# A two-layer graph network on one core: gate sums carried as a 65th column per head, one pipeline between the layers, skip rows mixed from PSUM, own rows kept turned

## The chip, the cores and the metric

One core of one Trainium2 chip. The metric is the device time of one launch in microseconds, lower is better. The engines are TensorE (PE in the profile, its weight loads PEld), VectorE (DVE), ScalarE (ACT), GpSimd (POOL) and SyncE (SP); SP and ACT also issue plain DMAs and POOL issues the indirect gathers.

## The reference

3125 nodes of 256 features (25 tiles of 128 nodes), 53125 edges sorted by destination (416 tiles of 128 edges, padded). Two layers, each with a layer norm and relu in front and a residual behind:

```python
h = relu(layernorm(x))
q, k, v, skip = h@Wq.T+bq, h@Wk.T+bk, h@Wv.T+bv, h@Wskip.T+bskip      # 4 heads of 64
e = (q[src] * k[dst]).sum(per head) / 8 ; ex = exp(e - segment_max(e, dst))
rst = segment_sum(ex * v[src], dst) / segment_sum(ex, dst)
g = sigmoid(concat([skip, rst, skip - rst]) @ Wgate.T + bgate)       # one number per node
rst = layernorm(g*skip + (1-g)*rst) * ln_w + ln_b ; x = x + prelu(rst, prelu_a)
h = relu(layernorm(x))
h_neigh = segment_sum(h[src]*edge_weight, dst) / max(degree, 1)
out = x + concat([h_neigh, h]) @ W.T + b
```

## The kernel before, in words

All is fp32. The kernel is written by hand in raw engine programs with semaphores: each of four blocks gives every engine its own list of instructions in program order, and a barrier stands between blocks. A "step" is one pair of an edge tile and a node tile that it touches; there are 440 steps.

**Block 1, projections (0 to about 125 us).** Per node tile T PE turns the normalised rows (`turn_h`), which ACT copies over `xs[:, T, :]`, so that from here on `xs` holds the turned rows; then PE multiplies by `wT` into two banks: q and v (512 columns) and k with one column for the skip part of the gate (257 columns). DVE adds the biases (L558 for q and v, L561 for k, L562 for the gate column `zs`), and SP stores q and v as rows of 2048 B in `qv_tab` in DRAM (L264). Between the first twelve tiles DVE and PE build the tables of steps (`read_edges`, `staircase`, `select`, ...). `turn_gate` (L539) makes the gate's weights.

**Block 2, edges of the first layer (125 to 717 us).** For each of the 440 steps POOL gathers 128 rows of 2048 B from `qv_tab` into `ring` (L658, 36 slots); a gather into a slot waits for the sum of the step 36 earlier. PE spreads k over the edges (L767), DVE multiplies (L875) and reduces (L882) to scores, the running maximum and the exponential follow, ACT scales v (four instructions of 64 columns a step, L719), PE sums by a one-hot matrix (`sum_v`, L781, 261 columns: 256 sums, 4 denominators, the degree), seven groups of four steps behind the scores, and DVE adds to `acc` (L956). `kx` holds k and is loaded with x again at the end of the block.

**Block 3, the middle (717 to 839 us).** PE multiplies all 25 tiles by Wskip and adds the bias with one more matmul (1 row of ones by `bsk`, L1247, fp32), ACT copies each to `xs` (L1207). In the meantime DVE, per group of 6, 6, 6, 5 and 2 tiles, divides `acc` by the denominators (L1080), takes the dot product of each tile with the gate vector (L1082), and after ACT's exponential finishes the gate (L1089 to L1091); ACT scales `acc` by one minus the gate (L1168). Then a second loop over the same groups: `mix` (L1113), statistics, layer norm, weights, prelu, residual on `kx` (`onto_x`), statistics again, then ACT normalises (`h2_rows`), PE turns the rows (`turn_rows`), ACT copies them to a ring `hT` of three, PE multiplies by the first half of W (`multiply_rows`), ACT (6 pairs of tiles) or DVE (7 pairs) copies y to `acc`, SP stores it to `y_tab`.

**Block 4, edges of the second layer (839 to 1346 us).** Each of the 416 edge tiles needs 128 rows of y (1024 B). POOL gathers 383 of them by indirect DMA into `y_ring` (L1346, 38 slots); every twelfth (`EVERY = 12`, 33 tiles, `BY_PE`) is picked by PE instead with 25 one-hot matmuls of 512 columns over `y_parts` (L1442), whose one-hots ACT builds in two instructions per five tiles (L1380, L1381) from the source indices that SP loads and DVE offsets (L1480). PE sums each step (L1463), DVE adds it to `kx` (L1514). Every 17 steps PE also turns a tile of `xs` (`turn_own`, L1421), ACT copies it to `ownT` (L1395), and PE multiplies it by the second half of W with the bias in a fp32 matmul (`multiply_own`, L1429, L1430). ACT issues the stores of the output at the end.

Of the kernel before, what the change touches and what calls it, by code (L numbers as in the profile page):

```python
# [25 lines left out]
P = 128  # L26
# [3 lines left out]
def gnn_kernel(nc, x, src, dst, edge_weight, Wq, bq, Wk, bk, Wv, bv, Wskip, bskip, Wgate, bgate,  # L30
# [25 lines left out]
    DEN = D  # L56
    DEG = D + HEADS
    AW = D + 8
# [5 lines left out]
    qv_tab = nc.dram_tensor("qv_tab", (NT * P, 2 * D), F32, kind="Internal").ap()  # L64
    y_tab = nc.dram_tensor("y_tab", (NT * P, D), F32, kind="Internal").ap()

    with ExitStack() as ctx:
# [15 lines left out]
        bsk = sb("bsk", [1, D])  # L83
        gate_w = sb("gate_w", [P, D])
# [7 lines left out]
        e_place = sb("e_place", [1, STEPS], I32)  # L92
        e_count = sb("e_count", [1, STEPS], I32)
# [50 lines left out]
        KW = D + 1  # L144
        wT = pj("wT", [P, 2, 2 * D + KW])
        skip_off = pj("skip_off", [P, 1])
        bias = pj("bias", [P, 4 * D])

# [29 lines left out]
        sel = tb("sel", [ER, EC, STEPS])  # L178
        pcol_i = tb("pcol_i", [P, 1], I32)
# [5 lines left out]
        qv_out = tb("qv_out", [P, 2, 2 * D])  # L185
        dot = tb("dot1", [P, 3, D])
        gate_u = tb("gate_u", [P, D])

# [32 lines left out]
        with nc.Block() as block:  # L221
# [16 lines left out]
            def _(sp):  # L238
# [21 lines left out]
                sp.dma_start(bsk[:, :], bskip.unsqueeze(0)).then_inc(small_in, 16)  # L260
# [8 lines left out]
                sp.wait_ge(small_in, 48)  # L269
# [159 lines left out]
            def _(dve):  # L429
# [38 lines left out]
                def read_edges():  # L468
# [7 lines left out]
                    V.tensor_tensor(e_start[:, :, 0], e_dst[:, :, 0], prev_f[:, :], ALU.not_equal)  # L476
                    f(V.tensor_tensor(gate_w[:, :], gate[:, D:2 * D], gate[:, 2 * D:3 * D], ALU.subtract))
# [61 lines left out]
                def turn_gate():  # L539
                    dve.wait_ge(gate_in, 16)  # L540
                    f(V.tensor_tensor(gate_u[:, :], gate[:, 0:D], gate[:, 2 * D:3 * D], ALU.add))
# [4 lines left out]
                    last.then_inc(gate_turned, 1)  # L546
                    dve.wait_ge(bias_in, 64)
                    f(V.scalar_tensor_tensor(dot[:, 2, :], bias[:, 3 * D:4 * D], 1.0, gate_u[:, :], ALU.mult, ALU.mult, accum_out=skip_off[:, 0:1]))

                turn_gate()  # L550

                def body(T, i, b, last):
# [15 lines left out]
                pairs(body, [read_edges, staircase, select, nothing, read_dst, read_src, read_wgt, read_starts, read_reach, read_rows, read_turned_src])  # L568
# [16 lines left out]
        RW = 2 * D + 8  # L585
        EX = 2 * D
# [51 lines left out]
        with nc.Block() as block:  # L638
# [32 lines left out]
            def _(act):  # L671
# [39 lines left out]
                def scale_v(g, u):  # L711
# [5 lines left out]
                    for h in range(HEADS):  # L717
                        part = one_step(r, D + h * DH, D + (h + 1) * DH)
# [140 lines left out]
            def _(dve):  # L859
# [74 lines left out]
                def fade_open(c, tile):  # L934
                    dve.wait_ge(fade_spread, c)
                    dve.wait_ge(sums_added, c * U)
                    a = acc[:, bass.ds(tile, 1), 0:D].rearrange("p o (h d) -> p (o h) d", h=HEADS)
                    V.scalar_tensor_tensor(a, fade_X.unsqueeze(2).to_broadcast([P, HEADS, DH]), 1.0, a, ALU.add, ALU.mult).then_inc(faded, 1)
# [4 lines left out]
                def scale_late(g, u):  # L943
# [3 lines left out]
                    v_rows = one_step(r, D, 2 * D).rearrange("p (h d) -> p h d", h=HEADS)  # L947
                    V.tensor_tensor(v_rows, v_rows, one_step(r, EX, EX + HEADS).unsqueeze(2).to_broadcast([P, HEADS, DH]), ALU.mult).then_inc(scaled_late, 1)

# [87 lines left out]
        b1s = sb("b1s", [1, D])  # L1037
# [3 lines left out]
        dot = tb("dot2", [P, 6, D])  # L1041
        zc = tb("zc", [P, NT])
# [3 lines left out]
        hT = tb("hT2", [P, 3, 2, 2, P])  # L1046
        BOUNDS = [0, 6, 12, 18, 23, NT]
# [6 lines left out]
        BY_DVE = FIRST[LAST - 2]  # L1054

        with nc.Block() as block:  # L1056
            w1_in, vecs_in, w1_turned, w1_copied = sem("w1_in"), sem("vecs_in"), sem("w1_turned"), sem("w1_copied")
            centered1, rooted1, centered2, rooted2 = sem("centered1"), sem("rooted1"), sem("centered2"), sem("rooted2")
            z_ready, e_ready, gate_ready, faded = sem("z_ready"), sem("e_ready"), sem("gate_ready"), sem("faded")
            norm1_ready, normed, affine_ready, relu_ready = sem("norm1_ready"), sem("normed"), sem("affine_ready"), sem("relu_ready")  # L1060
            norm2_ready, h2_ready, h2_turned, h2T_ready = sem("norm2_ready"), sem("h2_ready"), sem("h2_turned"), sem("h2T_ready")
            skip_done, skip_kept = sem("skip_done"), sem("skip_kept")
            y_done, y_kept, y_kept_late = sem("y_done"), sem("y_kept"), sem("y_kept_late")
            y_stored = sem("y_stored")

            def tile_of(t, T):
                return t[:, T, 0:D]

            def keep_y(eng, copy, k, lo, hi, kept):
                eng.wait_ge(y_done, k + 1)  # L1070
                copy(acc[:, lo:hi, 0:D], bank[3 + k % 3][:, 0:(hi - lo) * D].rearrange("p (n d) -> p n d", d=D)).then_inc(kept, 1)

            @block.vector
            def _(dve):
                f = Chain(dve, "between_chain").follow

                def gate_sum(g):
                    lo, hi = GROUPS[g]
                    rst = acc[:, lo:hi, 0:D].rearrange("p t (h d) -> p t h d", h=HEADS)
                    f(V.tensor_tensor(rst, rst, rden[:, lo:hi, :].unsqueeze(3).to_broadcast([P, hi - lo, HEADS, DH]), ALU.mult))  # L1080
                    for T in range(lo, hi):
# [56 lines left out]
                for g in range(LAST + 1):  # L1138
                    gate_sum(g)
                    if g >= 1:  # L1140
                        gate(g - 1)
# [410 lines left out]
```

## Time and profile before

| | us |
|---|---|
| median of 3 runs | 1377.7 (1337.96, 1377.7, 1381.11) |
| the profiled execution, its own time | 1347.56 |
| its span | 1345.7 |
| busy: PE, DVE, ACT, POOL | 1165.7, 1069.0, 889.7, 815.1 |
| mean granted TensorE clock | 0.957 of full |

The three runs lie at two levels, 1338 and about 1380; the profiled execution is near the lower one. The span is the first to the last instruction. How to read it: the shares of busy time are means over four blocks with different limits, so each block is read by itself, by the stretches of time given above. For a stretch the profile gives the busy time of each engine; for a line it gives the duration of its instructions, how long its engine sat idle in front of them and what ended that idle time. A gap called "issue" is one in which the engine waited for nothing that the profile shows.

### The profile page before, as it was taken

The numbers are of one execution on the slowest core, as the hardware profiler recorded it, in microseconds if no ns is written. First come the engines' busy times: TensorE is split into PE (matmuls) and PEld (weight loads), VectorE is DVE, ScalarE is ACT, GpSimd is POOL, SyncE is SP. The second block draws the span as 40 slices with busy tenths as digits, with TensorE's granted clock in tenths as the row PEclk, the third lists the DMA queues.
The fourth block names the chain that finished last, engine by engine and source line by source line (L and its number), as shares of the span: only waits on it lengthen the run. The fifth ranks groups of instructions, "written<-read, shape, count | busy, mean of one in ns | idle before, by whom it ended". The sixth has DMA issues, their size and how long they took to land. (4 is left out here: it accounts for less than half of the span.)

```text
span 1345.7 us, 22219 instructions
## 1 busy us (share of the span) xinstructions
PE 1165.7 (87%) x5153; PEld 870.3 (65%) x5153; DVE 1069.0 (79%) x2596; ACT 889.7 (66%) x2652; POOL 815.1 (61%) x857
## 2 busy tenths in 40 slices
PE   5887799999999999999989627799999999989986
PEld 3444577777777777777755325477777777767763
DVE  4554689999999999999987596767777777777676
ACT  2121499899899899899892556466666666666540
POOL 3002777777777777777730000877777777777774
PEclk8898799999999999999999869799999999999998
DMA  7113777777777777777760002333333333333335
GB/s 196 39 70 106 209 202 207 206 208 209 205 206 206 208 209 207 206 209 205 208 193 24 0 9 90 90 106 110 109 110 109 104 110 110 106 110 108 110 107 168
DMA packets 78562, 192.02 MB, mean 143 GB/s; under 512 B 15683, under 2 KB 34276, under 8 KB 78438
## 3 DMA queue, kind: packets, MB, share of 16 engines
q0 software_dynamic: 54096, 166.24, 42.9%
q1 hardware_dynamic: 20832, 21.15, 4.9%
q10 hardware_dynamic: 3510, 3.20, 0.7%
q8 instruction: 50, 0.82, 0.3%
q14 instruction: 74, 0.61, 0.1%
HBM read 177.50 MB, written 13.03 MB: 142 GB/s over the span
## 5 line engine op out<-in xcount | busy, mean ns | idle before, releaser
L658 POOL DMA_INDIRECT ring<-qv_tab,v_src x440 | 426.9, 970 | 242.3 <-POOLq L221 108.5
L1346 POOL DMA_INDIRECT y_ring<-y_tab,e_idx x383 | 377.3, 985 | 270.1 <-POOLq L1056 153.7
L719 ACT ACTIVATE ring<-ring 128x64 f32<-128x64 f32 x1720 | 430.0, 334 | 0.0
L1514 DVE SCALAR_TENSOR_TENSOR kx<-bank,rdeg,kx 128x256 f32 x440 | 212.6, 483 | 117.0 <-PE bank L1463 109.5
L767 PE MATMUL bank<-kx,hotT 128*128 x880 | 240.8, 399 | 41.6 <-ACT hotT L676 41.6
L1463 PE MATMUL bank<-y_ring,hot 128*128 x880 | 241.8, 395 | 37.8 <-SPq L1369 19.4
L781 PE MATMUL bank<-ring,hot 128*128 128x261 f32 x880 | 257.0, 391 | 3.0 <-DVE acc L956 2.7
L1442 PE MATMUL bank<-y_parts,src_hot 128*128 128x512 f32 x825 | 247.9, 430 | 11.2 <-ACT src_hot L1381 10.9
L767 PEld LDWEIGHTS bank<-kx,hotT 128*128 128x128 f32 x880 | 164.2, 195 | 97.2 <-issue 76.7
L1463 PEld LDWEIGHTS bank<-y_ring,hot 128*128 128x128 f32 x880 | 162.6, 193 | 88.7 <-issue 64.1
L956 DVE TENSOR_TENSOR acc<-acc,bank 128x261 f32 x440 | 183.7, 418 | 10.6 <-PE bank L781 6.7
L1442 PEld LDWEIGHTS bank<-y_parts,src_hot 128*128 128x128 f32 x825 | 154.7, 190 | 48.6 <-ACT src_hot L1381 19.2
L1380 ACT ACTIVATE src_hot<-src_off,piece_id 128x640 fp32r<-128x640 f32 x165 | 136.6, 828 | 68.7 <-PE bank L1442 58.4
L781 PEld LDWEIGHTS bank<-ring,hot 128*128 128x128 f32 x880 | 151.6, 191 | 31.3 <-issue 8.8
L875 DVE TENSOR_TENSOR ring<-ring,bank 128x512 f32<-128x512 f32 x220 | 148.0, 679 | 15.5 <-DMA ring<-qv_tab,v_src 8.1
L1474 DVE TENSOR_SCALAR hot<-iota_f,v_loc,v_wgt 128x128 f32<-128x128 f32 x440 | 157.5, 361 | 1.2 <-issue 1.2
L1381 ACT ACTIVATE src_hot<-src_hot,ones 128x640 fp32r<-128x640 f32 x165 | 137.0, 830 | 5.4
L882 DVE TENSOR_REDUCE score<-ring 128x16 f32<-128x1024 f32 x110 | 133.2, 1211 | 0.8
L676 ACT COPY hotT<-bank 128x512 f32<-128x512 f32 x110 | 63.3, 575 | 82.0 <-PE bank L756 82.0
L866 DVE TENSOR_TENSOR hot<-iota_f,v_loc 128x512 f32<-128x512 f32 x110 | 74.9, 682 | 0.0
L756 PE MATMUL bank<-ident,hot 128*128 128x128 f32 x440 | 67.8, 278 | 7.7 <-DVE hot L866 7.7
L423 PE MATMUL bank<-wT,xs 128*128 128x512 f32 (+1 forms) x200 | 70.5, 497 | 0.0
(244 smaller groups left out, 988.9 us busy)
## 6 DMA issues: line engine op xcount, KB each, us to landing
ring<-qv_tab,v_src POOLq DMA_INDIRECT x440, 3.7
qv_tab<-qv_out SPq DMA_DIRECT2D x25, 256.0 KB, 2.0
y_ring<-y_tab,e_idx POOLq DMA_INDIRECT x383, 2.8
y_tab<-acc SPq DMA_DIRECT2D x12, 256.0 KB, 2.2
out_dram<-kx ACTq DMA_DIRECT2D x24, 128.0 KB
xs<-in_x_dram SPq DMA_DIRECT2D x4, 640.0 KB, 14.3
kx<-in_x_dram SPq DMA_DIRECT2D x4, 640.0 KB
src_i<-in_src_dram SPq DMA_DIRECT2D x33, 64.0 KB, 2.9
```

Of the source, the lines that this page charges most:

```text
L658: pool.indirect_dma_start(one_step(r, 0, 2 * D), None, qv_tab, bass.IndirectOffsetOnAxis(ap=v_src[:, r:r + 1], axis=0)).then_inc(got[r % R ...
L719: A.activation(part, part, ACT.Copy, scale=one_step(r, EX + h, EX + h + 1)).then_inc(scaled, 1)
L767: mm = T_.matmul(spread_bank[n % 3][:, (u % 2) * D:(u % 2 + 1) * D], hotT[:, g % 2, u, :], kx[:, bass.ds(tiles[(g * Q + u) % U], 1), :], s ...
L781: T_.matmul(sum_bank[r % 3][:, 0:DEG + 1], hot_of(r), one_step(r, D, D + DEG + 1), start=True, stop=True).then_inc(sums_done, 1)
L875: V.tensor_tensor(qs, qs, spread_bank[n % 3][:, :].rearrange("p (u d) -> p u d", u=2), ALU.mult).then_inc(qk_used, 1)
L956: V.tensor_tensor(a, a, sum_bank[r % 3][:, 0:DEG + 1], ALU.add).then_inc(sums_added, 1)
L1346: pool.indirect_dma_start(y_ring[:, e % RH, :], None, y_tab, bass.IndirectOffsetOnAxis(ap=e_idx[:, e:e + 1], axis=0)).then_inc(y_got[e % R ...
L1381: A.activation(src_hot[:, n % 2, :, :], src_hot[:, n % 2, :, :], ACT.Relu, bias=ones[:, 0:1], scale=-1.0).then_inc(src_hot_ready, 1)
L1442: last = T_.matmul(bank[5][:, 0:2 * D], src_hot[:, n % 2, j, :], y_parts[:, T, :], start=(T == 0), stop=(T == NT - 1))
L1463: T_.matmul(bank[r % SB][:, 0:D], hot[:, r % HR, :], y_ring[:, bass.ds(places[r % LOADED], 1), :], start=True, stop=True).then_inc(sums_do ...
L1474: V.tensor_scalar(hot[:, r % HR, :], iota_f[:, 0:P], v_loc[:, r:r + 1], v_wgt[:, r:r + 1], ALU.is_equal, ALU.mult).then_inc(hot_ready, 1)
L1514: V.scalar_tensor_tensor(row, bank[r % SB][:, 0:D], rdeg[:, bass.ds(tiles[r % U], 1)], row, ALU.mult, ALU.add).then_inc(sums_added, 1)
```

## The change

It adds a column to every head of v, so that the dot product of v with the gate vector is summed along with v; it merges the two loops of the middle into one; it keeps the turned rows of the second layer in `xs`; and it changes constants of the last block.

- **Block 1.** `turn_gate` also makes `gate_w` products: four columns of `wT` (Wv times the gate vector, per head) and four offsets `gate_off`. The second matmul of a tile has 261 columns for 257. DVE writes `qv_out` in three instructions (q; v into heads of 65; the four gate columns, which come from the second bank), and only the third allows the store. Rows of `qv_tab` are 516 numbers, 2064 B, for 512. The gate's offset now waits for the bias vectors before PE gets `gate_turned`. A new `split_biases` at tile 11 makes each of two bias vectors a sum of three bf16 rows (eight small DVE instructions, each waiting for the one before); SP loads these with one more DMA. `e_place` and `e_count` are U16.
- **Block 2.** A gather moves 2064 B a row, ACT scales 65 columns, `sum_v` has 265 columns, `add_sum` too.
- **Block 3.** The gate of all 25 tiles is made at the start from the carried column: no dot products. Each group is divided and scaled by one minus the gate in one instruction (`weigh`), `mix` reads the skip rows in PSUM (three banks, two tiles each) and writes `xs`; ACT's copies of skip rows and its scaling by one minus the gate are gone. The bias of a skip row is a bf16 matmul of three rows. `skip_rows(g + 1)` stands ahead of `turn_rows(g - 2)` and `multiply_rows(g - 2)` in PE's order. The turned rows are copied back over `xs` (no `hT`). Groups are 6, 6, 6, 4, 3 tiles; ACT copies 9 pairs of y, DVE 4.
- **Block 4.** No `turn_own` and no copy to `ownT`, since `xs` holds turned rows; the bias is a bf16 matmul. `EVERY = 11`: 36 tiles picked by PE, 380 gathered.

```diff
-    DEN = D
+    HW = DH + 1
+    VW = HEADS * HW
+    ROW = D + VW
+    DEN = VW
...
-    qv_tab = nc.dram_tensor("qv_tab", (NT * P, 2 * D), F32, kind="Internal").ap()
+    qv_tab = nc.dram_tensor("qv_tab", (NT * P, ROW), F32, kind="Internal").ap()
...
+                def split_biases():
+                    dve.wait_ge(small_in, 64)
+                    f(V.tensor_copy(bias_piece[:, 0, :, :], bias_in3[:, :, :]))
+                    f(V.tensor_tensor(bias_rest[:, 0, :, :], bias_in3[:, :, :], bias_piece[:, 0, :, :], ALU.subtract))
...
                     dve.wait_ge(rows_stored[b], i * 16 + 16)
-                    V.tensor_tensor(qv_out[:, b, :], bank[2 + 2 * b][:, :], bias[:, 0:2 * D], ALU.add).then_inc(rows_ready, 1)
+                    V.tensor_tensor(qv_out[:, b, 0:D], bank[2 + 2 * b][:, 0:D], bias[:, 0:D], ALU.add)
+                    V.tensor_tensor(qv_out[:, b, D:ROW].rearrange("p (h w) -> p h w", h=HEADS)[:, :, 0:DH],
...
                     dve.wait_ge(proj_done, T * 2 + 2)
+                    V.tensor_tensor(qv_out[:, b, D:ROW].rearrange("p (h w) -> p h w", h=HEADS)[:, :, DH],
+                                    bank[3 + 2 * b][:, D + 1:D + 1 + HEADS], gate_off[:, :], ALU.add).then_inc(rows_ready, 1)
...
-                    pool.indirect_dma_start(one_step(r, 0, 2 * D), None, qv_tab,
+                    pool.indirect_dma_start(one_step(r, 0, ROW), None, qv_tab,
...
-        BOUNDS = [0, 6, 12, 18, 23, NT]
+        BOUNDS = [0, 6, 12, 18, 22, NT]
...
-        BY_DVE = FIRST[LAST - 2]
+        BY_DVE = FIRST[LAST - 1]
...
                 def mix(g):
                     lo, hi = GROUPS[g]
+                    dve.wait_ge(weighed, g + 1)
                     for T in range(lo, hi):
-                        dve.wait_ge(skip_kept, T + 1)
-                        dve.wait_ge(faded, T + 1)
-                        last = V.scalar_tensor_tensor(tile_of(acc, T), tile_of(xs, T), zz[:, T:T + 1], tile_of(acc, T), ALU.mult, ALU.add)
+                        dve.wait_ge(skip_done, min(T // 2 * 2 + 2, NT))
+                        last = V.scalar_tensor_tensor(xs[:, T, :].rearrange("p (h d) -> p h d", h=HEADS),
+                                                      skip_at(T).rearrange("p (h d) -> p h d", h=HEADS), t_b[:, T:T + 1],
...
+                gates()
+                weigh(0)
+                for g in range(LAST + 2):
+                    if g <= LAST:
+                        mix(g)
+                    if g >= 2:
+                        norm_of(g - 2, rooted2, norm2_ready)
+                    if g <= LAST:
+                        center_of(xs, g, centered1)
...
                     if g >= 1:
                         affine(g - 1)
+                    if g <= LAST:
+                        norm_of(g, rooted1, norm1_ready)
+                    if g < LAST:
+                        weigh(g + 1)
                     if g >= 1:
                         onto_x(g - 1)
...
+                for g in range(LAST + 3):
+                    if g < LAST:
+                        skip_rows(g + 1)
+                    if g >= 2:
+                        turn_rows(g - 2)
+                        multiply_rows(g - 2)
...
-        EVERY = 12
+        EVERY = 11
...
-                    if at == 4 and T < NT:
-                        turn_own(T)
...
-                    T_.matmul(bank[7][:, 0:D], ones[0:1, :], b1s[0:1, :], start=False, stop=True).then_inc(own_done, 1)
+                    T_.matmul(bank[7][:, 0:D], ones_b[:, :], bias_parts[:, 1, :], start=False, stop=True).then_inc(own_done, 1)
```

## Rows read from the trace of the kernel before

**Rows 1.** The head of the profile's page: the span.

```profile
span 1345.7 us, 22219 instructions
```

**Rows 2.** Busy time by stretch: stretch, length, engines' busy, clock, DMA share, GB/s.

```profile
300.00:685.00 385.00, 358.29 (x1799) 279.24 (x1800) 368.28 (x786) 349.77 (x1439) 292.96 (x303) 1.00 0.72 207
...
717.00:760.00 43.00, 42.71 (x156) 24.88 (x157) 23.50 (x86) 16.67 (x49) 0.00 (x0) 1.00 0.06 19
760.00:793.00 33.00, 0.48 (x5) 0.24 (x3) 31.41 (x83) 19.08 (x37) 0.00 (x0) 0.57 0.00 0
793.00:840.00 47.00, 33.75 (x150) 27.64 (x150) 34.63 (x88) 29.54 (x59) 0.08 (x1) 0.86 0.21 70
...
860.00:1320.00 460.00, 427.70 (x1837) 333.74 (x1838) 342.47 (x909) 282.17 (x382) 350.18 (x361) 1.00 0.38 108
```

**Rows 3.** Line 658, first layer's gathers: ns min/median/max, start range, idle before, landing.

```profile
L658 POOL DMA_INDIRECT ring<-qv_tab,v_src x440: 942/946/1464, 125.5 to 685.3; - x147
...
  issue: 83.5, 274
  PE bank L781: 50.4, 165
...
DMA to landing us min/median/max: 3.4/3.7/5.6
```

**Rows 4.** Line 1346, the second layer's gathers, the same view.

```profile
L1346 POOL DMA_INDIRECT y_ring<-y_tab,e_idx x383: 942/946/2737, 839.9 to 1332.7; - x192
...
  issue: 78.9, 259
...
DMA to landing us min/median/max: 2.6/2.8/5.5
```

**Rows 5.** DMA queue of the gathers, 300 to 400 us: packets, MB, share.

```profile
q0 software_dynamic: 6256, 20.51, 71.1%
```

**Rows 6.** Groups of the middle, 717 to 840 us: busy, mean ns, idle before.

```profile
L1082 DVE SCALAR_TENSOR_TENSOR dot<-acc,gate_w 128x256 f32<-128x256 f32 x25 | 9.0, 420 | 0.2
...
L1080 DVE TENSOR_TENSOR acc<-acc,rden 128x1536 f32<-128x1536 f32 (+2 forms) x5 | 7.4, 1486 | 0.0
...
L1082 DVE DVE_READ_ACCUMULATOR dot<-acc,gate_w 128x1 f32 x25 | 2.0, 80 | 0.0
...
L1173 ACT ACT_TABLE_LOAD x1 | 1.3, 1283 | 0.0
...
L1089 DVE TENSOR_SCALAR zz<-zz 128x6 f32<-128x6 f32 (+2 forms) x5 | 0.8, 164 | 18.5 <-ACT zz L1209 18.5
```

**Rows 7.** PE's timeline in the skip multiply, 723 to 728 us: start, length.

```profile
724.00 1.13 PE L1246 MATMUL bank<-wskT,xs 128*128 128x256 f32 x4
725.06 0.69 PE L1247 MATMUL bank<-bsk,ones 1*128 1x256 f32 x2
725.69 1.13 PE L1246 MATMUL bank<-wskT,xs 128*128 128x256 f32 x4
```

**Rows 8.** Timelines of the middle: one group's cycle on DVE, and the end.

```profile
778.96 2.43 DVE L1113 SCALAR_TENSOR_TENSOR acc<-xs,zz,acc 128x256 f32<-128x256 f32 x6
...
794.20 0.46 DVE L1113 SCALAR_TENSOR_TENSOR acc<-xs,zz,acc 128x256 f32<-128x256 f32 x1
...
836.12 0.69 DVE L1071 COPY acc<-bank 128x512 f32<-128x512 f32 x1 [1.30 <-PE bank L1278]
...
839.92 0.94 POOL L1346 DMA_INDIRECT y_ring<-y_tab,e_idx  x1 [153.71 <-POOLq L1056]
```

**Rows 9.** DVE's timeline in the projections, 84 to 126 us.

```profile
95.87 0.69 DVE L558 TENSOR_TENSOR qv_out<-bank,bias 128x512 f32<-128x512 f32 x1 [1.39 <-PE bank L423]
```

**Rows 10.** The second layer: groups of the picks; timeline of one stretched gather.

```profile
L1442 PE MATMUL bank<-y_parts,src_hot 128*128 128x512 f32 x825 | 247.9, 430 | 11.2 <-ACT src_hot L1381 10.9
...
1178.39 0.82 DVE L1480 TENSOR_TENSOR src_off<-src_i,node_id 128x640 f32<-128x640 int32 x1 [0.62 <-DMA src_i<-in_src_dram]
...
1178.64 1.40 POOL L1346 DMA_INDIRECT y_ring<-y_tab,e_idx  x1 [0.30 <-issue]
```

More of the change, by code:

```diff
@@ L567, in body @@
                         variance(T // NB + 1)
-                pairs(body, [read_edges, staircase, select, nothing, read_dst, read_src, read_wgt, read_starts, read_reach, read_rows, read_turned_src])
+                pairs(body, [read_edges, staircase, select, nothing, read_dst, read_src, read_wgt, read_starts, read_reach, read_rows, read_turned_src, split_biases])
         def load_node_tiles(eng, i):
@@ L1075, in _ @@
                 f = Chain(dve, "between_chain").follow
[L1077 to L1081, printed above, removed]
-                        last = V.scalar_tensor_tensor(dot[:, T - lo, :], tile_of(acc, T), 1.0, gate_w[:, :], ALU.mult, ALU.mult, accum_out=zz[:, T:T + 1])
-                    f(last)
-                    V.scalar_tensor_tensor(zz[:, lo:hi], zz[:, lo:hi], bg[:, 0:1], zs[:, lo:hi], ALU.add, ALU.add).then_inc(z_ready, 1)
@@ L1130, in onto_x @@
                     center_of(kx, g, centered2)
-                V.memset(eps[:, :], 1e-5)
-                V.tensor_scalar(one_less[:, :], pa[:, :], -1.0, 1.0, ALU.mult, ALU.add)
-                V.tensor_scalar(rdeg[:, :], acc[:, :, DEG], 1.0, None, ALU.max)
-                f(V.tensor_scalar(rden[:, :, :], acc[:, :, DEN:DEN + HEADS], 1e-30, None, ALU.max))
-                V.reciprocal(rdeg[:, :], rdeg[:, :])
-                f(V.reciprocal(rden[:, :, :], rden[:, :, :]))
[L1138 to L1141, printed above, removed]
@@ L1142, in _, with weigh @@
-                for g in range(LAST + 1):
-                    mix(g)
-                    if g == 0:
-                        gate(LAST)
-                        dve.wait_ge(vecs_in, 48)
+                def weigh(g):
+                    lo, hi = GROUPS[g]
+                    sums = by_head(acc, lo, hi)[:, :, :, 0:DH]
+                    V.tensor_tensor(sums, sums, rden[:, lo:hi, :].unsqueeze(3).to_broadcast([P, hi - lo, HEADS, DH]), ALU.mult).then_inc(weighed, 1)
+                gates()
+                weigh(0)
@@ L1152, in _ @@
                     if g >= 1:
                         onto_x(g - 1)
[L1154 to L1156 removed]
                 norm_of(LAST, rooted2, norm2_ready)
                 for k in range(BY_DVE, FIRST[LAST + 1]):
[L1159 to L1160 removed]
+                    keep_y(dve, V.tensor_copy, k, y_kept_late)
             @block.scalar
@@ L1163, in _ @@
             def _(act):
-                def fade_rows(g):
-                    lo, hi = GROUPS[g]
-                    act.wait_ge(gate_ready, g + 1)
-                    for T in range(lo, hi):
-                        A.activation(tile_of(acc, T), tile_of(acc, T), ACT.Copy, scale=zc[:, T:T + 1]).then_inc(faded, 1)
                 def root(g, centered, rooted):
@@ L1219, in _ @@
                     norm_rows(g)
-                    if g == 0:
-                        for k in range(2):
-                            act.wait_ge(w1_turned, k + 1)
-                            A.copy(w1T[:, 2 * k:2 * k + 2, :], bank[6 + k][:, :].rearrange("p (k d) -> p k d", k=2)).then_inc(w1_copied, 1)
                     if g >= 3:
-                        keeps(g - 3, 1)
+                        keeps(g - 3)
                     if g >= 2:
-                        h2_rows(g - 2)
                         copies(g - 2)
@@ L1230, in _ @@
                         root(g - 1, centered2, rooted2)
-                    if g < LAST:
-                        root(g + 1, centered1, rooted1)
                 relu_rows(LAST)
@@ L1237, in _ @@
                 h2_rows(LAST)
+                keeps(LAST - 2)
                 copies(LAST)
@@ L1335, in gnn_kernel @@
             src_in = [sem("pe_src_in0"), sem("pe_src_in1")]
-            own_turned, own_copied, own_done, own_added = [sem("own_" + n) for n in "turned copied done added".split()]
+            own_done, own_added = [sem("own_" + n) for n in "done added".split()]
             @block.gpsimd
```

225 lines of the change are left out of this document (111 added, 114 removed).

## The prediction

> **What bounds the kernel now.** I read the span first [rows 1], then the busy times by stretch, because the four blocks have different limits [rows 2], then the line that runs through each block without a pause. In the steady part of the first layer PE, DVE and ACT are busy 93, 96 and 91% and POOL only 76% [rows 2], and yet POOL sets the pace: its 440 gathers last 0.946 us at the median, and the idle time ahead of them, 83.5 + 50.4 = 133.9 us over 439 gaps, is 0.305 us each, whatever its end is put down to [rows 3]. Busy time and gaps together (0.970 x 440 = 427, plus 134) make 561 us, which is the whole time from the first gather at 125.5 to the end of the last at 686.2. POOL never waits there; a gather costs 1.25 us and some are stretched. The second layer reads the same way: 383 gathers between 839.9 and 1333.6, 0.946 us at the median, gaps of 78.9/259 = 0.305 us [rows 4]; that is 1.289 us a gather, stretches included. PE is at 93% there [rows 2] and has a little slack. A stretch is seen in [rows 10]: a gather issued 0.25 us into a DVE operation with two operands in SBUF takes 1.40 us.
>
> Between the two layers POOL has nothing to do. The middle, from 717.3 to the first gather of the second layer at 839.92 [rows 8], costs 122.6 us and nothing lies beside it. It has two halves. In the first, PE is busy 42.7 of 43 us and DVE only 23.5: skip rows are multiplied at 725.69 - 724.00 = 1.69 us a tile [rows 7], and DVE's gates stand behind them through ACT's copies (18.5 us of waiting at L1089 [rows 6]). In the second, DVE is busy 31.4 of 33 us and PE idle, then DVE 34.6 of 47. DVE's work there is 89.5 us in all [rows 2].
>
> **The middle after the change.** From DVE's 89.5 us go the 25 dot products (9.0 + 2.0) and the small gate operations of five groups (four of some 0.8 to 1.1 us in all 25 tiles, 3.7 us; L1089 is one [rows 6]); three fewer copies of y, at 0.69 each less the shorter forms, give 1.7. Added are the gates of all tiles at once: about nine small operations at 0.16 to 0.25, 1.6 us. `weigh` is L1080 in other words (7.4 us stays, the stride of 65 changes no count), `mix` keeps its 2.43 us for six tiles [rows 8]. DVE's work becomes 74.7 us.
>
> Then the waits that are left, in order of time. ACT's square-root table load, 1.3 us [rows 6], and the root itself stand bare in group 0: 1.6. The skip rows of a tile cost 1.06 us (725.06 - 724.00) plus the new bias matmul, which no row shows; from above it costs the fp32 one's 0.63 (725.69 - 725.06), from below nothing; it makes one pass over 256 columns where two were made, so I take 0.2 and 1.25 us a tile. Group 0's six tiles are done at 717.3 + 7.5 = 724.8, when DVE, with 3.5 us of gates and 1.75 of `weigh`, has nearly reached the end of its `mix`: 0.4. Then PE turns W and waits for two copies of it, so group 1's skip rows end near 735, and DVE stands 1.5. In the last groups ACT's order (nine tiles of rows, three copies, then the root) holds `norm_of(3)` some 2.2. After `norm_of(4)` comes the tail: ACT turns to the last three tiles, PE cannot start the pairs 9 and 10 before ACT has copied pairs 6 and 7, which `keeps(LAST - 2)` does behind `h2_rows(LAST)`, then three tiles are turned, copied, multiplied and kept: 12 us, of which 2.7 are DVE's copies, so 9.6. Short pauses between dependent operations are 2 to 4. Sum: 74.7 + 1.6 + 0.4 + 1.5 + 2.2 + 9.6 + 3 = 93. From the last copy of y to the first gather it is 836.12 + 0.69 to 839.92 = 3.1 [rows 8]. So 96 us for 122.6: **26.5 saved**. PE must keep up: a cycle of six tiles takes DVE 794.20 - 778.96 = 15.2 now [rows 8] and 17.0 with `weigh`; PE has 7.5 us of skip rows and some 8 of turning and multiplying in it, and the third pair of a group waits for ACT's copy, so it just fits. Bounds: 33 saved if the tail and the start hide, 19 if each cycle is 1.5 us longer.
>
> **Block 1.** PE's four more columns are nothing. DVE's tile takes 0.3 us more, and it sits idle 1.39 us a tile in the steady part [rows 9]: covered, but where PE waits for a table of DVE's (about five times) the four gate columns are 0.2 late each, 1 us, and the last store leaves 0.4 later. `turn_gate` waits for the biases; DVE then waits for the edges anyway. `split_biases` puts eight dependent operations on 512 numbers in front of tile 12, not less than L1089's 0.16 each and not more than L558's 0.69: 1.3 to 5.5 us, taken as 4; PE runs one tile ahead, so some 1.5 come through. **+3**, between +1 and +6.
>
> **Block 2.** 440 gathers of 2064 B. No row has a row of this size. The nearest are 2048 B with 0.946 us and 1024 B with 0.946 us [rows 3, 4]: POOL's time doesn't depend on the bytes. So 0, and from below nothing either, since the number of rows is the same. The transfer itself is off the path as long as it is under 1.27 us: the 16 queues are 71.1% busy [rows 5], 0.90 us a gather; it binds from 42% more. More latency is covered less: 3.7 us at the median against 2.8 for half the bytes, so it grows by 0.01 with the size. PE and DVE each do four more of 261 columns, 0.01 us a step beside POOL. **+1** (from 0 to +5, since PE, DVE and ACT are all within some per cent of POOL's pace).
>
> The transfers do have a rule against them. In [rows 5] 20.51 MB are 78.2 gathers of 262 kB, with 80 packets each, 16 of which are small: 64 for 128 rows, two rows in 4096 B. By the Trainium skill (DMA: Bandwidth & Descriptors, SWDGE vs HWDGE vs iDMA) a packet should hold at most 4096 B; two rows of 2064 B would not fit, and a gather would take 128 packets. The same page (How a descriptor splits into AXI transactions) says that a read which doesn't start on a 256 B boundary fetches the bytes below it too; an estimate by that is some 7% more for rows at multiples of 2064 B, and the sum would stay. No row here shows such a row.
>
> **Block 4.** Three gathers fewer, 3 x 1.289 = 3.9 us off POOL's path; three more offsets by L1480 stretch a gather by up to 0.45 each [rows 10]. PE gets 75 more picks, 3 x 5 x 1.2 (five at 0.43 pipelined take less than their sum) = 17 us, and loses the turning and half the bias, 25 x 0.9 = 23: its slack doesn't shrink, and ACT's is large. **-2.6**, between -6 and +4.
>
> **Sum.** +3 + 1 - 26.5 - 2.6 = -25.1 against the profiled execution's own 1347.56: **1323 us** (1322.5), 1.9% less. The median of the runs, 1377.7, is 30 us above that execution, at the upper of their two levels; there the same sum gives 1353. I forecast 1323, at the profile's level, and let the range hold the other.
>
> **Rivals.** (a) *The wide gather costs POOL more*: this one ends slower. The place is L658: if a row that doesn't pair with the next makes POOL write more, each 0.01 us is 4.4 us. From 0.056 us (6%) the gain is gone, from 0.12 us (13%) the kernel is over 2% slower; 0.1 would give 1323 + 44 = 1367. For it: no row of 2064 B has been seen. Against: 64 or 32 packets a gather make no difference between [rows 3] and [rows 4]. 0.12. (b) *Transport*: the latency that a first-layer gather may gain before the ring of 36 slots closes is about 1 us; if unaligned rows take 2 us more, POOL waits about once in 20 steps, 22 times 1 us, and the gain shrinks to 3: 1345. The rule on 256 B boundaries speaks for it, the 71.1% against. 0.06. (c) *PE paces the middle*: the clock was at half level for part of 760 to 793, where PE idled (mean 0.57 [rows 2]); if gaps let it fall again, a tile of skip rows costs 2.5 us and the cycle is PE's, 3 us longer in four of them: 1337. 0.12. (d) *The picks at every eleventh tile* tighten the chain of index load, offset, one-hot and pick: each next offset comes one step sooner after the last one-hot of the one before; with 0.4 us lost in each of 36 rounds: 1338. 0.08.
>
> **How the numbers follow.** The likeliest case, as summed, has the remaining 0.62, and its own range is 1310 to 1334 by the terms' bounds, which don't all fall together. 2% (about what a measurement of this kernel can tell from no change) is 27 us from the profiled time; in the likeliest case a little under half the chance lies beyond it, with 0.10 more from an even better tail than the range's middle: faster 0.38. Slower needs most of (a), and the two levels of the runs: 0.11. The rest, 0.51, is within 2%. The range that leaves out 2 in 10 must hold the upper level's 1353 and the lower end of the likeliest case: 1303 to 1358.
>
> **What would show it.** Block 1 ends 3 us later; L658 keeps 0.946 and its gaps of 0.305, with 144 packets a gather if rows stopped pairing; block 2 lasts what it did; the middle is 96 us with DVE about 75 busy and the clock at 1.00; 380 gathers in the last block at about 1.29. It is wrong if L658's median has risen, if a gap "PE" above 0.305 us stands ahead of it, if PE's share in the middle is full, or if DVE waits in front of L1480.

## The result, and the profile after

| | before | after |
|---|---|---|
| median of the runs, us | 1362.27 (1337.96 to 1381.11) | 1503.79 (1500.29 to 1507.51) |
| ratio to before, 95% interval | | 1.120 (1.117 to 1.122) |
| the profiled execution: time / span, us | 1347.56 / 1345.7 | 1499.33 / 1497.4 |

The changed kernel is 12% slower; 1323 us had been forecast. The kernel before runs at two levels, near 1342 and 1379 us; the ratios compare with the lower one, and everything below is told from them and from the spans of profiled executions (1345.7 us is one near the lower level).

First the head of the changed kernel's page, then its busy times by stretch (stretch, length, PE, PEld, DVE, ACT and POOL busy, granted clock, DMA share, GB/s):

```profile
span 1497.4 us, 22075 instructions
PE 1199.7 (80%) x5128; PEld 896.3 (60%) x5128; DVE 1070.5 (71%) x2598; ACT 893.2 (60%) x2609; POOL 812.0 (54%) x854
```

```profile
300.00:685.00 385.00, 358.17 (x1791) 277.23 (x1791) 367.43 (x782) 348.57 (x1430) 293.41 (x301) 1.00 0.75 208
...
722.00:770.00 48.00, 35.34 (x132) 21.88 (x132) 43.84 (x105) 19.79 (x37) 0.00 (x0) 0.83 0.05 17
770.00:817.00 47.00, 34.01 (x153) 27.67 (x151) 33.36 (x85) 27.50 (x55) 0.00 (x0) 0.92 0.21 70
860.00:1320.00 460.00, 350.05 (x1370) 275.15 (x1370) 254.22 (x670) 229.78 (x298) 264.60 (x276) 0.87 0.30 83
```

Against [rows 2], the steady first layer is as it was and the middle is shorter. The second layer is where no engine is busy any more: in the same 460 us PE went from 427.7 to 350.1 and POOL from 350.2 to 264.6, and the clock from 1.00 to 0.87. The two gather lines, as [rows 3] and [rows 4] had them, give the blocks' borders:

```profile
L687 POOL DMA_INDIRECT ring<-qv_tab,v_src x440: 942/946/1475, 129.1 to 690.5; - x147
...
  issue: 84.7, 278
  PE bank L810: 49.0, 161
...
DMA to landing us min/median/max: 3.4/3.8/5.6
```

```profile
L1360 POOL DMA_INDIRECT y_ring<-y_tab,e_idx x380: 940/946/2737, 817.6 to 1456.3; - x190
...
  PE bank L1461: 196.1, 148
...
  issue: 71.1, 231
```

| stretch | before, us | after, us | difference |
|---|---|---|---|
| start to first gather | 125.5 | 129.1 | +3.6 |
| first to last gather of layer 1 | 559.8 | 561.4 | +1.6 |
| last gather of layer 1 to first of layer 2 | 154.6 | 127.1 | -27.5 |
| first gather of layer 2 to the end | 505.8 | 679.8 | +174.0 |

They add up to 151.7 us, the difference of the spans. A gather of layer 2 still costs POOL 0.946 us; what is new stands in front of it: 196.1 us of idle time end with L1461, the multiplication of a step, where the kernel before had 37.5. Of the 174.0 us, 145.9 lie between the first and the last gather and 28.1 behind the last. The next question is what L1461 waits for. PE's waits from 830 to 1490 us (in total, times, longest):

```profile
PE bank L1461 <- issue: 148.0, 20, 8.6
PE bank L1442 <- DVE y_ring L1490: 8.8, 25, 1.8
PE bank L1429 <- issue: 7.4, 1, 7.4
```

The waits end by "issue": no other engine and no DMA. There are 21, of 6.2 to 8.6 us and 7.4 on average, about 31 us apart. The loop has 440 steps, and its only part that comes every 20 steps is the reading of `e_place` and `e_count` into registers. Those reads belong to no busy time, but the view of one source line shows them. Here the two lines of the changed kernel (count: ns min/median/max, first and last start):

```profile
L1449 PEldq TENSOR_LOAD <-e_place x22: 4717/4726/4750, 817.1 to 1467.0; - x22
...
L1451 PEldq TENSOR_LOAD <-e_count x22: 4717/4718/5531, 821.9 to 1471.8; - x22
```

and the same two of the kernel before, with one line more that will matter:

```profile
L1449 PEldq TENSOR_LOAD <-e_place x22: 1355/1358/1367, 839.4 to 1319.8; - x22
...
L1451 PEldq TENSOR_LOAD <-e_count x22: 1353/1360/2087, 840.8 to 1321.2; - x22
...
L1403 ACTq TENSOR_LOAD <-tile_end x1: 5274/5274/5274, 1314.9 to 1314.9; - x1
```

Twenty 32-bit integers took 1.36 us, twenty 16-bit ones take 4.72. That is 22 x (4.726 + 4.718 - 1.358 - 1.360) = 148 us more in TensorE's instruction stream. The edit is the one of block 1 that I had only listed: `e_place` and `e_count` are U16. The last row shows that the trace of before already had the price: `tile_end` is a 16-bit table of 24 values, and its one read took 5.27 us, 0.22 us a value.

### The profile page after: what moved, and what is told of

Same layout as the page of the kernel before. It is cut to its first block and busy times, and to the rows that moved or that the text cites. A ratio compares the mean times of both kernels' runs of the same rounds, so it can differ in the third digit from the quotient of the medians.

```text
span 1497.4 us, 22075 instructions
## 1 busy us (share of the span) xinstructions
PE 1199.7 (80%) x5128; PEld 896.3 (60%) x5128; DVE 1070.5 (71%) x2598; ACT 893.2 (60%) x2609; POOL 812.0 (54%) x854
## 5 line engine op out<-in xcount | busy, mean ns | idle before, releaser
L1360 POOL DMA_INDIRECT y_ring<-y_tab,e_idx x380 | 372.4, 980 | 393.3 <-PE bank L1461 196.1
L748 ACT ACTIVATE ring<-ring 128x65 f32<-128x65 f32 x1720 | 431.6, 335 | 0.0
L1461 PE MATMUL bank<-y_ring,hot 128*128 x880 | 260.9, 422 | 164.9 <-issue 148.0
L1394 ACT ACTIVATE src_hot<-src_off,piece_id 128x640 fp32r<-128x640 f32 x180 | 149.4, 830 | 275.5 <-PE bank L1442 227.8
L1461 PEld LDWEIGHTS bank<-y_ring,hot 128*128 128x128 f32 x880 | 178.0, 210 | 216.4 <-issue 183.3
L1442 PE MATMUL bank<-y_parts,src_hot 128*128 128x512 f32 x900 | 289.6, 455 | 9.6 <-DVE y_ring L1490 8.8
L810 PE MATMUL bank<-ring,hot 128*128 128x265 f32 x880 | 260.0, 394 | 3.1 <-DVE acc L985 2.7
L1442 PEld LDWEIGHTS bank<-y_parts,src_hot 128*128 128x128 f32 x900 | 181.3, 204 | 56.8 <-issue 14.7
L985 DVE TENSOR_TENSOR acc<-acc,bank 128x265 f32 x440 | 185.5, 422 | 9.1 <-PE bank L810 4.5
L810 PEld LDWEIGHTS bank<-ring,hot 128*128 128x128 f32 x880 | 151.3, 190 | 31.8 <-issue 8.5
L1395 ACT ACTIVATE src_hot<-src_hot,ones 128x640 fp32r<-128x640 f32 x180 | 149.5, 830 | 5.9
L1472 DVE TENSOR_SCALAR hot<-iota_f,v_loc,v_wgt 128x128 f32<-128x128 f32 x440 | 151.8, 347 | 1.2 <-issue 1.2
```

Of the source, the lines that this page charges most:

```text
L748: A.activation(part, part, ACT.Copy, scale=one_step(r, EX + h, EX + h + 1)).then_inc(scaled, 1)
L810: T_.matmul(sum_bank[r % 3][:, 0:DEG + 1], hot_of(r), one_step(r, D, D + DEG + 1), start=True, stop=True).then_inc(sums_done, 1)
L985: V.tensor_tensor(a, a, sum_bank[r % 3][:, 0:DEG + 1], ALU.add).then_inc(sums_added, 1)
L1360: pool.indirect_dma_start(y_ring[:, e % RH, :], None, y_tab, bass.IndirectOffsetOnAxis(ap=e_idx[:, e:e + 1], axis=0)).then_inc(y_got[e % R ...
L1394: apart.follow(A.activation(src_hot[:, n % 2, :, :], src_off[:, :, :], ACT.Square, bias=piece_id[:, q:q + 1], scale=-1.0))
L1395: A.activation(src_hot[:, n % 2, :, :], src_hot[:, n % 2, :, :], ACT.Relu, bias=ones[:, 0:1], scale=-1.0).then_inc(src_hot_ready, 1)
```

## The experiments

**1 to 4: which part of the change does it.** Three differences lie in the last block: the tables' width, EVERY = 11, the turned own rows. Theory A is the register reads, theory B my rival (d), the picks at every eleventh tile. Each is undone alone in the changed kernel and made alone in the kernel before.

```diff
-        e_place = sb("e_place", [1, STEPS], U16)
-        e_count = sb("e_count", [1, STEPS], U16)
+        e_place = sb("e_place", [1, STEPS], I32)
+        e_count = sb("e_count", [1, STEPS], I32)
```

> The changed kernel with the two step tables e_place and e_count held as 32-bit integers again, and nothing else altered. Theory A (register reads): in the changed kernel TensorE's weight sequencer reads 20 values of each table 22 times, at 4.72 us a read where the kernel before took 1.36 us; 44 reads x 3.36 = 148 us. By A the reads fall back to about 1.36 us, the 20 waits of about 7.4 us in front of the step's multiplication go, and the time is 1504 - 148 = 1356 us if TensorE paces the last block at 11 tiles a pick, or down to 1320 us if GpSimd paces it as forecast. Theory B (picks at every eleventh tile tighten a chain): the reads are only where the wait is seen; the time stays at 1480 to 1504 us.

Measured: **1327.33 us** (1324.04 to 1330.8), ratio to before 0.989 (0.984 to 0.995), span 1322.1. The span is 175.3 us below that of the changed kernel.

```diff
-        EVERY = 11
+        EVERY = 12
```

> The changed kernel with EVERY = 12 again (33 picks in place of 36), the 16-bit tables kept. Theory A: the 44 reads of 4.72 us stay, only three picks of 25 multiplications go from TensorE (about 3 x 7.5 = 23 us of its work at most): 1480 to 1504 us. Theory B: the chain slackens and the last block returns to about 506 us: 1320 to 1340 us.

Measured: 1493.77 us, ratio 1.113 (1.106 to 1.119). The reads stay at 4.72 us, and about ten us are all that goes.

The kernel before with the first diff reversed (I32 to U16):

> The kernel before with only e_place and e_count held as 16-bit integers. Theory A: 44 reads grow by 3.36 us each, 148 us in all; TensorE had a few tens of us of slack in the last block, so the time rises by 100 to 148 us, to 1450 to 1510 us. Theory B: nothing changes, 1340 to 1380 us.

Measured: **1522.9 us**, ratio 1.134 (1.126 to 1.142), span 1521.0, again 175.3 us above the kernel without the 16-bit tables. The price is above the upper end that I gave to theory A.

The kernel before with EVERY = 11:

> The kernel before with only EVERY = 11 (36 picks, 380 gathers). Theory A: within 20 us of the kernel before on either side, 1340 to 1385 us; three gathers fewer are worth 3.9 us, three picks more cost TensorE up to 17 us. Theory B: the last block grows by about 170 us, to about 1510 us.

Measured: 1373.84 us (1356.46 to 1392.79), too wide for a ratio; the span of the profiled execution is 1355.9, 10 us above that of before. Theory A holds in all four, B in none: the two tables' width, done or undone alone, is 175 us in either kernel. Here are PE's waits in the first of them, in the stretch from 830 us to the end:

```profile
PE bank L1461 <- SPq L1383: 13.1, 8, 4.3
PE bank L1442 <- DVE y_ring L1490: 10.6, 27, 1.1
PE bank L1461 <- DVE hot L1472: 5.7, 6, 1.6
PE bank L1461 <- DVE kx L1512: 2.7, 4, 0.9
PE bank L1461 <- issue: 1.8, 1, 1.8
```

The stops of 7.4 us are gone, and POOL's line is back to the form of [rows 4]:

```profile
L1360 POOL DMA_INDIRECT y_ring<-y_tab,e_idx x380: 942/946/2738, 817.3 to 1303.4; - x190
...
  issue: 77.4, 254
  PE bank L1461: 38.1, 125
```

**Why 148 us of reads cost 175.** The pages' first lines tell. The 32-bit version:

```profile
PE 1163.5 (88%) x5128; PEld 871.5 (66%) x5128; DVE 1071.9 (81%) x2598; ACT 893.0 (68%) x2609; POOL 809.9 (61%) x854
```

PE does the same 5128 multiplications in 1163.5 us there and in 1199.7 in the changed kernel, 36.2 us more; its idle time is 1322.1 - 1163.5 = 158.6 against 297.7 us, 139.1 more. Together 175.3. In the last block alone the shares are 38.4 us of busy and 136.6 of idle time. So the stops themselves cost a little less than the reads, because work already handed over covers their beginning, and the rest is the clock. One stop in the changed kernel, PE's timeline (start, length) and then three stretches around it:

```profile
1077.74 1.21 PE L1461 MATMUL bank<-y_ring,hot 128*128 x2 [7.40 <-issue]
1078.39 2.69 PE L1442 MATMUL bank<-y_parts,src_hot 128*128 128x512 f32 x5
```

```profile
1067.00:1073.00 6.00, 3.34 (x15) 2.47 (x14) 4.41 (x12) 3.70 (x6) 4.50 (x5) 1.00 0.42 120
1078.00:1082.00 4.00, 4.00 (x12) 3.14 (x12) 0.74 (x2) 0.81 (x1) 0.94 (x1) 0.54 0.11 33
1085.00:1099.00 14.00, 13.73 (x62) 11.25 (x61) 11.39 (x31) 9.78 (x14) 10.49 (x11) 1.00 0.36 102
```

A piece of a pick, five multiplications, takes 2.69 us behind the stop, at a clock of 0.54 (the lower of the two levels, 1.2 GHz, for nearly all of the 4 us), and 1.51 us twenty microseconds later.

```profile
1098.34 1.51 PE L1442 MATMUL bank<-y_parts,src_hot 128*128 128x512 f32 x5
```

It is so behind every stop: in the 4 us that follow each of the 22 pairs of reads the granted clock is 0.50 to 0.55, and PE is busy for 80.4 of these 88 us. At the upper level that work would take 45 us by these two pieces (1.51 for 2.69), and 40 by the step's multiplications (four take 2.07 us behind several stops and 1.02 elsewhere). So an estimate for what the lower level costs is 35 to 40 us, the size of the 36.2 and 38.4.

**5 to 7: what a read costs.** Width could stand for the number of bytes, the number of tables or the number of reads. Both tables packed into one of 32 bits have the bytes of the two 16-bit ones:

```diff
-                    V.tensor_scalar(e_count[:, :], r_row[0:1, :], 1.0, None, ALU.add)
...
-                    V.scalar_tensor_tensor(e_place[:, :], rounds[:, :], float(-RH), r_row[0:1, :], ALU.mult, ALU.add)
+                    f(V.scalar_tensor_tensor(rounds[:, :], rounds[:, :], float(-RH), r_row[0:1, :], ALU.mult, ALU.add))
+                    f(V.scalar_tensor_tensor(rounds[:, :], rounds[:, :], 1024.0, r_row[0:1, :], ALU.mult, ALU.add))
+                    V.tensor_scalar(e_step[:, :], rounds[:, :], 1.0, None, ALU.add)
...
+                        _, steps = nc.values_load_multi_w_load_instructions(e_step[0:1, bass.ds(r, LOADED)], engines=[pe.engine],
...
-                        pe.wait_ge(landed, counts[r % LOADED + 1] & 1023)
+                        pe.wait_ge(landed, steps[r % LOADED + 1] & 1023)
...
-                    ... y_ring[:, bass.ds(places[r % LOADED], 1), :] ...
+                    ... y_ring[:, bass.ds(nc.s_assert_within(steps[r % LOADED] >> 10, ...), 1), :] ...
```

> The changed kernel with both step tables packed into one of 32 bits (count + 1024 x place, the same bytes as the two of 16 bits), read once for 20 steps; the place comes out of the register by a shift, the count by the mask that was there. Theory A (a read costs 4.72 us for 20 values of 16 bits and 1.36 us for 20 of 32): 22 reads of 1.36 us = 30 us stand in TensorE's queue, against 44 x 4.72 = 208 us in the changed kernel and 60 us with two 32-bit tables. If GpSimd paces the last block the 30 us saved against the two 32-bit tables are hidden, 1320 to 1330 us; if TensorE paces it, down to 1300 us. Theory A' (what costs is the number of bytes or of tables, not the width): the time stays above 1400 us.

Measured: 1326.91 us, ratio 0.987 (0.983 to 0.990). Its reads:

```profile
L1449 PEldq TENSOR_LOAD <-e_step x22: 1356/1362/1857, 822.2 to 1298.2; - x22
```

So neither the bytes nor a packed register is the trouble, and the 30 us saved against two 32-bit tables hardly show in the time. The spans tell where they went: the last block takes 500.7 us for 504.8, and the first gather, behind the two more dependent operations that do the packing, comes at 134.2 us for 128.2 (131.4 in the latest of the runs without the packing). Then only `e_place` in 32 bits:

> The changed kernel with only e_place held in 32 bits, e_count left in 16. Theory A: 22 reads of 4.72 us and 22 of 1.36 us, 74 us more than with both in 32 bits (1327 us). If each stall only adds, 1401 us; if the slack of TensorE in front of each takes some of it, down to 1370 us; if each also brings a stretch at the lower clock, as 175 us lost for 148 us of reads suggests, up to 1415 us.

Measured: 1422.36 us (1417.37 to 1428.46), ratio 1.056: 95 us above both in 32 bits for 74 us of reads, over the 1415 that I gave as its upper end. Its page has PE busy for 1205.5 us, 42.0 more than with both in 32 bits, but that execution was the slowest of the four; the kernel of experiment 8, with the same durations of reads, has 23.6 more. So half the extra reading brings between some 24 and 42 us of the lower clock, and whether that is less than the 36 of the whole these runs do not settle. And ten values a read, `e_place` in 32 bits, `e_count` in 16:

```diff
-    LOADED = 20
+    LOADED = 10
```

> The changed kernel with e_place in 32 bits, e_count in 16, and LOADED = 10, so that both tables are read ten values at a time, 44 reads each. Per value theory: a read of ten 16-bit values takes half of 4.72 us, 2.4 us, and one of ten 32-bit values about 0.7 to 1.0 us, and the whole stays near that of the kernel with LOADED = 20, 1385 to 1415 us. Per read theory: ten 16-bit values take 4.7 us again, 44 x 4.7 = 207 us stand in the queue, and the time is about 1500 us.

Measured: 1425.57 us, one run, over the 1385 to 1415 of the per value theory. Its reads:

```profile
L1449 PEldq TENSOR_LOAD <-e_place x44: 1072/1748/3368, 819.6 to 1404.9; - x44
...
L1451 PEldq TENSOR_LOAD <-e_count x44: 2388/2393/3851, 820.7 to 1407.4; - x44
```

Ten 16-bit values take 2.39 us and twenty took 4.72: 0.233 us for each further value, and next to nothing once per read. The per read theory is out. The 32-bit line was a surprise, and it explains at least part of the miss: the median of 1748 stands for no read. In the trace they alternate, 22 of 1.07 to 1.09 us and 22 of 2.40 us and more, and the second kind starts 40 bytes beyond a multiple of 80.

**8: is it the start address?** The 32-bit version again, with one table shifted by 4 bytes and the other by 16:

```diff
-        e_place = sb("e_place", [1, STEPS], I32)
-        e_count = sb("e_count", [1, STEPS], I32)
+        place_room = sb("place_room", [1, STEPS + 8], I32)
+        e_place = place_room[0:1, 1:1 + STEPS]
+        count_room = sb("count_room", [1, STEPS + 8], I32)
+        e_count = count_room[0:1, 4:4 + STEPS]
```

> The changed kernel with both step tables in 32 bits, but each a slice of a tile with some room in front: e_place begins one element (4 bytes) into its tile, e_count four elements (16 bytes). In the kernel with LOADED = 10 the reads of ten 32-bit values alternated between 1.08 us (those starting on a multiple of 80 bytes) and 2.41 us (those 40 bytes further), so two theories stand. Theory S (start address: a read of 32-bit values that does not start on a multiple of 16 bytes goes value by value, at the 0.24 us a value of the 16-bit ones): the 22 reads of e_place take 4.7 to 4.9 us, those of e_count stay at 1.36 us, and the time is that of the kernel with one 16-bit table, 1410 to 1430 us. Theory W (width alone counts, the 2.41 us have another cause, such as a read that follows a short one): both stay at 1.36 us and the time at 1327 us.

Measured: **1420.0 us** (1416.42 to 1424.61), ratio 1.057 (1.054 to 1.060), that of the kernel with one 16-bit table. Its reads:

```profile
L1451 PEldq TENSOR_LOAD <-place_room x22: 4745/4754/4763, 819.9 to 1387.2; - x22
...
L1453 PEldq TENSOR_LOAD <-count_room x22: 1358/1360/1380, 824.7 to 1392.0; - x22
```

Theory S holds. A 32-bit table that begins 4 bytes late takes 4.754/20 = 0.238 us a value, like a 16-bit one; 16 bytes late is no harm. Here PE is busy for 1187.1 us and idle for 227.4, 23.6 and 68.8 more than with both tables aligned. The clock falls less surely behind these shorter stops of some 3 to 5 us: in the 4 us behind the reads it was 1.00 in three of 22 cases and 0.50 to 0.64 in the others. The 16-bit tables were slow at every slice, whichever its offset.

**9: does it matter how the reads are dealt out?** The changed kernel with LOADED = 10:

> The changed kernel, both tables in 16 bits, with LOADED = 10: 88 reads of ten values in place of 44 of twenty. At the 2.39 us already seen for ten 16-bit values they take 88 x 2.39 = 210 us in TensorE's queue, as the 208 us of the changed kernel. Theory total (each us of reading is a us lost, however it is dealt out): 1500 us. Theory stall (work already handed to TensorE covers the first us or so of each stop, so two stops of 4.8 us cost less than one of 9.4): 1440 to 1480 us.

Measured: 1463.8 us (1462.99 to 1466.11), ratio 1.088 (1.086 to 1.090). The 88 reads of 2.39 us add up to the same 210 us, and yet it is 40 us faster than with 44 of 4.72. Theory stall holds: there are 22 stops more, and each has its beginning covered by work already handed over, about 2 us of it (9.44 us of reads leave 7.4 us of waiting). By the spans, 1464.1 against 1497.4, PE's idle time fell from 297.7 to 1464.1 - 1208.0 = 256.1 us, 41.6 less, and its busy time for the same multiplications rose by 8.3: the clock gives nothing back.

**10, 11: the picks, with the fault removed.** The 32-bit version with EVERY = 12:

> The changed kernel with both tables in 32 bits and EVERY = 12, so that of the changes in the last block only the turned own rows and their bias in halves are left. By the forecast's main term (three gathers fewer, 3 x 1.289 = 3.9 us) it is 4 us slower than with EVERY = 11, 1331 us; by the rival in which picks at every eleventh tile tighten the chain it is 15 us faster, 1312 us; by a price of 10 us for EVERY = 11, as the kernel before with EVERY = 11 would have it in its profiled run (1355.9 against 1345.7 us), 1317 us.

Measured: 1325.83 us, ratio 0.986 (0.982 to 0.991), the same as 1327.33 with EVERY = 11. All three expectations missed: neither the 4 us of three gathers nor a price. (With the 16-bit tables, where TensorE is late, the same edit had saved ten.) The traces show where the three gathers went. With 12, the gathers run from 819.2 to 1308.2 and the end comes 12.9 us after the last; with 11, from 817.3 to 1303.4, 2.9 us shorter, and the end comes 18.7 us after. What POOL saves is given back behind the last gather.

The packed version with EVERY = 10:

> The changed kernel with the packed 32-bit table and EVERY = 10: 39 picks and 377 gathers in place of 36 and 380. If GpSimd's gathers set the pace of the last block, three fewer at 1.289 us are worth 3.9 us against the packed kernel (1327 us): 1323 us. If with the short reads TensorE is already as near the bound, three picks more are three times some 7 us of multiplications of which only part finds room: 1327 to 1345 us. The idle time of GpSimd in front of its gathers tells which: gaps of 0.305 us throughout in the first case, longer ones in the second.

Measured: 1355.57 us (1348.58 to 1357.85), ratio 1.008 (1.005 to 1.012), 29 us slower than with 11 and over the forecast of its second case. In PE's waits from 820 us on, the pick now waits in front of its bank for the low half of the one before, 33.4 us where the packed kernel with 11 had 18.1:

```profile
PE bank L1442 <- DVE y_ring L1488: 33.4, 34, 1.6
```

The gathers take 498.4 us from the first to the last where they took 488.0, and most of the loss, 31.8 - 12.7 = 19 us, stands between the last gather and the end. EVERY = 11 in the kernel before has the same sign (30.2 us behind its last gather, 13.0 with 12): there TensorE also turns the own rows. Why the work behind the last gather grows is not shown.

## Why the prediction was wrong

- **Block 1, +3** (between +1 and +6): measured +3.6. Right, and the term is no sharper than that: the first gather came at 128.2 to 131.4 us in the other runs with this block unpacked, and at 124.9 to 125.5 in those with the block of before.
- **Block 2, +1** (0 to +5): measured +1.6, with a median of 0.946 us a gather and landings of 3.8 for 3.7 us. Right. The rival in which the rows stop pairing is out. The gathers' queue from 300 to 400 us (packets, MB, share), as [rows 5]:

```profile
q0 software_dynamic: 6225, 20.57, 74.4%
```

  One gather is 128 x 2064 B = 264 kB, so these are 77.9 gathers of 80 packets, as before: two rows still travel in one packet of 4128 B. The trace has 28160 packets of 4128 B in this queue, 64 for each of the 440 gathers. The Trainium skill (DMA: Bandwidth & Descriptors, SWDGE vs HWDGE vs iDMA) says that a packet is preferably of at most 4096 B. I had read that as a limit; here the measurement decides, and it says that 4128 go as well. The share rose from 71.1 to 74.4%, 4.6%, with 0.8% more bytes a row; the rest, 3.8%, is about half of the 7% that I estimated from the same page's rule on 256 B boundaries, and no run here shows whether that rule is its cause.
- **The middle, -26.5** (-33 to -19): measured -27.5, and -25.7 in the 32-bit version. Right, and by its own steps: from 722.4 to 817.6 it lasts 95 us where 96 was the sum, DVE is busy 43.84 + 33.36 = 77.2 for "about 75", and the skip rows cost a tile 1.24 us (722.75 to 723.99; the next takes 1.27) where I took 1.25, with the bias matmul in bf16 at 0.21:

```profile
723.78 0.28 PE L1262 MATMUL bank<-bias_parts,ones_b 3*128 3x256 bf16 x1
723.99 1.13 PE L1261 MATMUL bank<-wskT,xs 128*128 128x256 f32 x4
```

  One sign of mine failed: the clock did not stay at 1.00, it was 0.83 and 0.92. PE had room for that (69.4 us busy of 95), so rival (c) cost nothing. Its price was also mis-added: 3 us in four cycles make 1334.5, not 1337.
- **Block 4, -2.6** (-6 to +4): measured **+174.0**. This is the step that failed, and in it the half sentence "its slack doesn't shrink". I had summed TensorE's multiplications, 17 us more and 23 less, and nothing that its queue issues beside them. The steps' register reads were missing from the sum on both sides: 60 us in the kernel before, 208 us after. The conversion of `e_place` and `e_count` to U16 had no term of its own in any block. What the 174 us consist of: 148 us of longer reads, less what TensorE's backlog covers, plus 36 to 41 us of lower clock (PE's busy time in the block is 494.2 us, against 453.4 before and 455.9 in the 32-bit version, for the same 1905 multiplications). Without them the block measures 504.8 us against 505.8, -1.0, and the four differences of the 32-bit version (+2.7, +0.4, -25.7, -1.0) add up to -23.6 against the forecast -25.1; its median of 1327.33 us is 0.3% from 1323. The -1.0 is inside the range, but partly by luck. The -2.6 was to come from three gathers fewer, and the 32-bit version with EVERY = 12, which has them all, takes 501.9 us for this block, 2.9 less. So as far as single executions tell, the gain came from the turned rows and the bias, and the picks gave some of it back. They were also priced low: 3 x 5 x 1.2 is 18 and not 17, and PE is busy 1163.5 - 1144.4 = 19.1 us more for them.
- **Rival (a)**, the wide gather costs POOL more: no, 0.946 us again. **(b)**, transport: no. **(d)**, the picks at every eleventh tile: not at 11, where undoing it alone in the 32-bit version changes nothing, and at 10 there is a loss (+29 us), but in another wait than the rival's: 33.4 us for DVE's addition of the low half (L1488) and 2.3 us for the one-hots. Its price, 36 x 0.4 us, gives 1337 and not 1338.
- **The case that decided was none of the rivals.** The signs that I had listed for being wrong do include the one that came, a gap put down to PE above 0.305 us, but for L658; it came at the second layer's gathers.

What the trace of before would have told, had I looked: among its register reads are the two rows of 1.36 us for twenty 32-bit values and one of 5.27 us for 24 16-bit ones. From the last, 0.22 x 20 = 4.4 us a read, 44 x (4.4 - 1.36) = 134 us, and the sum would have been some 1456 us. A price for a near case stands in the Trainium skill too (Runtime: NRT & Kernel Launch, Instruction fetch mechanics): the register loads that the runtime puts in, which read from HBM, cost about 200 ns a register, even in bulk. These tables lie in SBUF. Carried over to them, an estimate by that page is 4 us for every read of twenty, of either width, and the change would have cost nothing; the traces come near it for 16-bit and shifted tables (0.233 to 0.238 us a value) and disagree for 32-bit ones at multiples of 16 bytes (twenty in 1.36 us).

## What to carry to other kernels

A change of a table's element type is an edit of every instruction that reads it, register reads included; list the readers, and look each up in the trace by its line, since register reads count as busy time of no engine and no group shows them. Keep tables that a sequencer reads in 32 bits and start every slice on a multiple of 16 bytes; where room is short, pack two small fields into one 32-bit value and take them apart in the register, which cost the bytes of the 16-bit tables and none of the time of their reads here (22 of 1.36 us). When waits end by "issue" at a fixed distance, divide that distance by the length of a loop's step and look for what comes once in so many steps.

## What the hardware showed that I had not expected

- A register read of 32-bit values at a multiple of 16 bytes takes 1.07 to 1.09 us for ten and 1.36 us for twenty; of 16-bit values, or of 32-bit ones at other addresses (4 and 40 bytes were tried), 2.39 to 2.42 and 4.72 to 4.75 us, at the median or near it. 40 is a multiple of 8 and not of 16, so 8 is not enough. The offsets are those into the tile; where the tile itself begins is not in the trace.
- TensorE stands still for 7.4 of the 9.4 us of two such reads, and comes back at the lower clock level for some 4 us (0.50 to 0.55 granted, 22 times of 22); the same multiplications take 38 us longer over the block.
- The same total of reading costs 40 us less in 88 portions than in 44.
- Two rows of 2064 B still share a packet.
